# First layer norm taken from the transposed x, weight sums and the output mean moved

**Trace summary.** The page is one execution under the profiler, slowest core; times in us unless marked ns, Lnnn a source line. Parts: engine busy times, 40 slices in busy tenths (PEclk is TensorE's granted clock), DMA queues, the critical chain, the costliest instruction groups (busy, mean ns, idle before and its releaser), DMA issues.

```text
span 119.4 us, 4748 instructions
## 1 busy us (share of the span) xinstructions
PE 102.7 (86%) x2125; PEld 93.5 (78%) x2125; DVE 56.1 (47%) x137; ACT 40.9 (34%) x117; POOL 19.3 (16%) x33
## 2 busy tenths in 40 slices
PE   3999999897988979796979998992898995999880
PEld 1459989797978969796969897991796895998780
DVE  0634924414504690880006800069796835244862
ACT  4015321524322425122213476552121422771340
POOL 4005300303002920000000022221433000000200
PEclk9999999999999999999999999999999999999999
DMA  3899999999999999999999999999961000000003
GB/s 101 249 373 420 419 408 413 402 410 405 412 402 408 406 409 404 405 409 404 410 405 412 405 409 405 410 405 412 409 272 52 0 5 0 5 0 5 0 5 132
DMA packets 10323, 35.27 MB, mean 295 GB/s; under 512 B 1408, under 2 KB 1792, under 8 KB 10304
## 3 DMA queue, kind: packets, MB, share of 16 engines
q1 hardware_dynamic: 10160, 34.94, 74.4%
q10 hardware_dynamic: 144, 0.04, 0.1%
HBM read 34.58 MB, written 0.39 MB: 293 GB/s over the span
## 4 chain that ended last, share of the span: by engine, by line
PE 80%; DVE 7%; issue 7%; ACT 2%; POOL 1%; DVEq 0%; POOLq 0%
PE proj_ps L392 63%; PE mid L374 5%; DVE w_sum L685 3%; PE mid L456 2%; PE mid L545 2%; PE mid L421 2%; PE mid L430 1%; PE mid L479 1%; PE mid L439 1%; DVE x_sum L689 1%; PE turn_ps L446 1%; DVE res L742 1%; PE mid L529 1%; DVE stat L723 1%; ACT att L311 1%
## 5 line engine op out<-in xcount | busy, mean ns | idle before, releaser
L392 PE MATMUL proj_ps<-act_t,slots 128*64 128x96 f32 x768 | 35.0, 247 | 3.4 <-issue 3.4
L392 PE MATMUL proj_ps<-xn_t,slots 128*64 128x96 f32 x768 | 35.0, 247 | 2.6 <-issue 2.3
L392 PEld LDWEIGHTS proj_ps<-act_t,slots 128*64 128x64 f32 x768 | 32.9, 137 | 4.5 <-issue 4.3
L392 PEld LDWEIGHTS proj_ps<-xn_t,slots 128*64 128x64 f32 x768 | 32.7, 137 | 4.2 <-issue 3.7
L296 ACT ACTIVATE act_t<-proj_ps,small_sb 128x96 f32<-128x96 f32 x24 | 8.2, 340 | 25.2 <-PE proj_ps L392 25.2
L608 DVE COPY_PREDICATED winner<-att 96x384 f32<-96x384 uint32 x12 | 9.3, 773 | 8.2 <-ACT att L304 7.4
L392 PE MATMUL proj_ps<-out_t,slots 128*64 128x96 f32 x256 | 11.5, 246 | 1.2 <-DVE base L715 1.2
L392 PEld LDWEIGHTS proj_ps<-out_t,slots 128*64 128x64 f32 x256 | 10.9, 137 | 1.4 <-issue 1.4
L296 ACT ACTIVATE qk<-proj_ps,small_sb 128x96 f32<-128x96 f32 x16 | 5.4, 340 | 18.2 <-PE proj_ps L392 18.2
L685 DVE TENSOR_REDUCE w_sum<-slots 128x8 f32<-128x1024 f32 x8 | 9.5, 1207 | 0.0
L595 DVE TENSOR_TENSOR dst_hot<-const_sb,edges_f 128x576 bf16<-128x576 f32 x4 | 3.0, 759 | 12.6 <-PE mid L421 10.9
(11 more groups left out here) (107 smaller groups left out, 98.1 us busy)
## 6 DMA issues: line engine op xcount, KB each, us to landing
slots<-in_w_proj SPq DMA_DIRECT2D x56, 512.0 KB, 15.4
slots<-in_w_ternary SPq DMA_DIRECT2D x8, 512.0 KB, 15.5
x<-in_x SPq DMA_DIRECT2D x2, 192.0 KB, 3.0
x_t<-in_x_turned SPq DMA_DIRECT2D x1, 384.0 KB, 15.6
out<-res SPq DMA_DIRECT2D x2, 192.0 KB, 1.9
const_sb<-in_const SPq DMA_DIRECT2D x1, 160.5 KB, 4.2
edges_sb<-in_edges SPq DMA_DIRECT2D x1, 36.0 KB, 5.8
small_sb<-in_small ACTq DMA_DIRECT2D x1, 34.5 KB, 3.1
```

Source lines behind the costliest of these rows:

```text
L392: mm = nc.tensor.matmul(proj_ps[c:c + D, g % 2, 0:N], slots[:, g % SLOTS, k * P + c:k * P + c + D], operand[:, k, :], start=(k == 0), stop ...
```

**Old kernel.**

| What | us |
|---|---|
| median of 3 runs | 121.54 |
| the profiled execution's own time | 121.27 |
| its span | 119.4 |
| TensorE busy | 102.7 (86%) |
| VectorE busy | 56.1 (47%) |
| ScalarE busy | 40.9 (34%) |
| share of TensorE in the chain that ended last | 80% |
| "issue" (no wait that the profile shows) in that chain | 7% |

**Task.**

```python
q = x @ wq.T + bq;  k = x @ wk.T + bk;  v = x @ wv.T + bv      # x: layer norm of the input, 96 x 1024
q2 = q @ wiq.T + biq                                            # the same for k2, v2; 16 heads of 64
mask = ...                                                      # 96 x 96, last edge of 3072 wins, by edge type
attn = softmax(q2 @ k2.T * scale + mask)
x1 = x_in + (attn @ v2) @ wo.T + bo
...
x_int = clip(round(layernorm(x1) / act_scale), -127, 127)
out = x1 + (x_int * act_scale) @ (ternary - 1).T + bias         # layernorm: (x - mean) / sqrt(var + 1e-5)
```

**Change tried.** The input now arrives only transposed. VectorE adds its eight tiles, TensorE averages over the partitions, VectorE subtracts the mean, and the q chunks read this centred x without the division by the standard deviation. The variance is summed while they run, and VectorE multiplies the eight q chunks by 1/std as they leave PSUM, six of them from banks of their own; ScalarE then adds the bias in place. GpSimd makes the normalized x for k and v later. The sums over the output weights move to one per step of the value phase, the last two behind it; the sum of x moves ahead of the softmax reciprocals. The mean of x1 is taken behind output chunk 2 instead of in front of the end of chunks 0 and 1, and chunks 2 to 4 get their own banks. Seven keep-busy matmuls open the kernel instead of 13, and one group instead of two is primed in the last layer.

```diff
-WAIT_FOR_X = 13
+WAIT_FOR_X = 7
...
+OWN_BANK = 6
+STD_AFTER = 2
+X_PIECES = (slice(0, 2), slice(2, 5), slice(5, 8))
+
+WO_BANKS = (3, 0, 2)
...
-PRIMED = 16
+PRIMED = 8
...
+        def bank_of(g):
+            if 2 <= g < OWN_BANK:
+                return mid[:, g - 2, 0:N]
+            if WO + 2 <= g < WO + 2 + len(WO_BANKS):
+                return mid[:, WO_BANKS[g - WO - 2], 0:N]
+            return proj_ps[:, g % 2, 0:N]
...
-                sp.dma_start(x[:, h * W:(h + 1) * W], x_in[:, h * W:(h + 1) * W]).then_inc(s_x[h], 16)
-            sp.dma_start(const_sb[:], const).then_inc(s_const, 16)
+                sp.dma_start(x_t[:, 4 * h:4 * h + 4, :], x_turned[:, 4 * h:4 * h + 4, :]).then_inc(s_x[h], 16)
             for g in range(PROJ + T):
+                if g == 1:
+                    sp.dma_start(edges_sb[:], edges).then_inc(s_edges, 16)
                 if g == 2:
-                    sp.dma_start(edges_sb[:], edges).then_inc(s_edges, 16)
-                if g == 3 * T:
-                    sp.dma_start(x_t[:], x_turned).then_inc(s_x_t, 16)
+                    sp.dma_start(const_sb[:], const).then_inc(s_const, 16)
...
+                if i == 0:
+                    pool.wait_ge(s_x_rstd, 1)
+                    nc.gpsimd.tensor_tensor(xn_t[:], x_centred[:], x_rstd[:].unsqueeze(1).to_broadcast([P, T, N]),
+                                            ALU.mult).then_inc(xn_t_ready, 1)
+
+            pool.wait_ge(centred, 3)
...
+                if g < T:
+                    act.wait_ge(scaled, g + 1)
+                    nc.scalar.activation(dst, dst, ACT.Identity, bias=column(BIAS + g)).then_inc(evacuated, 1)
+                    return
...
-            act.wait_ge(s_var, 1)
-            nc.scalar.activation(ln[:, 14:15], ln[:, 13:14], ACT.Sqrt, bias=warm[0:N, 0:1]).then_inc(s_std, 1)
-
-            act.wait_ge(s_xn_turned, 1)
-            nc.scalar.activation(xn_t[:, 0:4, :], four(turn_ps[:, 0, 0:4 * N]), ACT.Copy).then_inc(xn_t_first, 1)
+            for i, tiles in enumerate(X_PIECES):
+                act.wait_ge(centred, i + 1)
+                nc.scalar.activation(x_sq[:, tiles, :], x_centred[:, tiles, :], ACT.Square).then_inc(x_squares, 1)
+            act.wait_ge(s_x_var, 1)
+            nc.scalar.activation(x_std[:], turn_ps[:, 1, 0:N], ACT.Sqrt, bias=warm[:, 0:1]).then_inc(s_x_std, 1)
...
+            pe.wait_ge(scratch_ready, 1)
+            keep_clock(WAIT_FOR_X)
             pe.wait_ge(pool_step, 1)
-            keep_clock(WAIT_FOR_X)
-            pe.wait_ge(s_const, 16)
-            for u in range(T):
-                if u % 4 == 0:
-                    pe.wait_ge(s_xn, u // 4 + 1)
-                mm = nc.tensor.transpose(turn_ps[:, u // 4, (u % 4) * N:(u % 4 + 1) * N], xn[:, u * P:(u + 1) * P],
-                                         ident[0:N, 0:N])
-                if u % 4 == 3:
-                    mm.then_inc(s_xn_turned, 1)
+            pe.wait_ge(x_summed, 4)
+            for c in range(0, P, D):
+                mm = nc.tensor.matmul(turn_ps[c:c + D, 0, 0:N], all_mean[:, 0:D], x_all[:], start=True, stop=True)
+            mm.then_inc(s_x_mean, 1)
...
-                if g >= 2:
+                if OWN_BANK <= g < T:
+                    pe.wait_ge(evacuated, g - OWN_BANK + 1)
+                if g >= T:
                     pe.wait_ge(evacuated, g - 1)
+                if g == 2 * T:
+                    pe.wait_ge(xn_t_ready, 1)
                 for k in range(T):
-                    if g == 0 and k == 0:
-                        pe.wait_ge(xn_t_first, 1)
-                    if g == 0 and k == 4:
-                        pe.wait_ge(xn_t_second, 1)
+                    if g == 0 and k in (0, 2, 5):
+                        pe.wait_ge(centred, (0, 2, 5).index(k) + 1)
                     if layer % 2 == 1 and o == 0 and k == T - 1:
                         pe.wait_ge(evacuated, g)
-                    mm = product(g, k, xn_t if layer % 2 == 0 else act_t)
+                    mm = product(g, k, act_t if layer % 2 == 1 else x_centred if layer == 0 else xn_t)
                 mm.then_inc(chunk_done, 1)
+                if g == STD_AFTER:
+                    pe.wait_ge(s_x_part, 1)
+                    for c in range(0, P, D):
+                        mm = nc.tensor.matmul(turn_ps[c:c + D, 1, 0:N], all_mean[:, 0:D], x_part[:], start=True, stop=True)
+                    mm.then_inc(s_x_var, 1)
 
             def votes(i):
                 pe.wait_ge(hot_ready, i + 1)
+                if i == 0:
+                    pe.wait_ge(evacuated, OWN_BANK)
...
-            pe.wait_ge(s_x_sum, 1)
-            mean_product(all_mean[:, 0:D], x_sum[:], True, False)
-            pe.wait_ge(s_w_mean, 1)
-            for k in range(5):
-                mean_product(w_mean_all[:, k, :], out_t[:, k, :], False, False)
             pe.wait_ge(out_t_ready, 7)
             for g in (WO, WO + 1):
                 for k in (5, 6):
                     product(g, k, out_t)
-            for k in (5, 6):
-                mean_product(w_mean_all[:, k, :], out_t[:, k, :], False, False)
             pe.wait_ge(out_t_ready, 8)
-            mean_product(w_mean_all[:, 7, :], out_t[:, 7, :], False, True).then_inc(s_mean_ps, 1)
             for g in (WO, WO + 1):
                 product(g, 7, out_t).then_inc(chunk_done, 1)
 
             for g in range(WO + 2, PROJ):
                 weights_landed(g)
-                pe.wait_ge(bank_read, g - WO - 1)
+                if g >= WO + 2 + len(WO_BANKS):
+                    pe.wait_ge(bank_read, max(2, g - WO - 1))
                 for k in range(T):
                     mm = product(g, k, out_t)
                 mm.then_inc(chunk_done, 1)
+                if g == WO + 2:
+                    pe.wait_ge(s_x_sum, 1)
+                    mean_product(all_mean[:, 0:D], x_sum[:], True, False)
+                    pe.wait_ge(s_w_mean, 1)
+                    for k in range(T):
+                        mm = mean_product(w_mean_all[:, k, :], out_t[:, k, :], False, k == T - 1)
+                    mm.then_inc(s_mean_ps, 1)
...
-            dve.wait_ge(s_x[0], 16)
-            nc.vector.bn_stats(ln[:, 0:6], x[:, 0:W])
-            dve.wait_ge(s_x[1], 16)
-            step(nc.vector.bn_stats(ln[:, 6:12], x[:, W:F]))
-            nc.vector.bn_aggr(ln[:, 12:14], ln[:, 0:12]).then_inc(s_var, 1)
+            for h in range(2):
+                dve.wait_ge(s_x[h], 16)
+                nc.vector.tensor_tensor(x_pair[:, h, :, :], x_t[:, 4 * h:4 * h + 2, :], x_t[:, 4 * h + 2:4 * h + 4, :],
+                                        ALU.add).then_inc(x_summed, 1)
+            dve.wait_ge(x_summed, 2)
+            nc.vector.tensor_tensor(x_pair[:, 2, :, :], x_pair[:, 0, :, :], x_pair[:, 1, :, :], ALU.add).then_inc(x_summed, 1)
+            dve.wait_ge(x_summed, 3)
+            nc.vector.tensor_tensor(x_all[:], x_pair[:, 2, 0, :], x_pair[:, 2, 1, :], ALU.add).then_inc(x_summed, 1)
+            dve.wait_ge(s_x_mean, 1)
+            for tiles in X_PIECES:
+                count = tiles.stop - tiles.start
+                nc.vector.tensor_tensor(x_centred[:, tiles, :], x_t[:, tiles, :],
+                                        turn_ps[:, 0, 0:N].unsqueeze(1).to_broadcast([P, count, N]),
+                                        ALU.subtract).then_inc(centred, 1)
...
+            dve.wait_ge(x_squares, 3)
+            nc.vector.tensor_reduce(x_part[:], x_sq[:].rearrange("p t n -> p n t"), AX.X, ALU.add).then_inc(s_x_part, 1)
...
+            def scale_columns(g):
+                dve.wait_ge(chunk_done, g + 1)
+                nc.vector.tensor_tensor(act_t[:, g, :], bank_of(g), x_rstd[:], ALU.mult).then_inc(scaled, 1)
...
+            dve.wait_ge(s_x_std, 1)
+            nc.vector.reciprocal(x_rstd[:], x_std[:]).then_inc(s_x_rstd, 1)
+            dve.wait_ge(s_x_rstd, 1)
+            for g in range(4):
+                scale_columns(g)
+            dve.wait_ge(pool_step, 7)
             one_hots(0)
+            for g in range(4, T):
+                scale_columns(g)
...
+            dve.wait_ge(base_x, 1)
+            nc.vector.tensor_reduce(x_sum[:], x_t[:].rearrange("p t n -> p n t"), AX.X, ALU.add).then_inc(s_x_sum, 1)
...
-            dve.wait_ge(base_x, 1)
-            nc.vector.tensor_reduce(x_sum[:], x_t[:].rearrange("p t n -> p n t"), AX.X, ALU.add).then_inc(s_x_sum, 1)
-            for j in range(3):
-                sum_weights(j)
             values_copy(0)
             for u in range(1, T):
                 values_copy(u)
                 out_copy(u - 1)
-                if u + 2 < T:
-                    sum_weights(u + 2)
-                if u + 2 == T:
-                    dve.wait_ge(sums, T)
-                    step(nc.vector.tensor_reduce(w_mean[:], w_sum[:].rearrange("p j k -> p k j"), AX.X, ALU.add))
-                    nc.vector.tensor_scalar(w_mean_all[:], w_mean[:].unsqueeze(2).to_broadcast([P, T, D]), 1.0 / F, None,
```

(76 more changed lines are left out.)

**Forecast.** TensorE was taken to set the time, holding 80% of the chain that ended last. Start 0.9 plus value phase 2.6 less second norm 1.0 gave 2.5 us saved: 119.0 us, range 117.2 to 120.5.

**Outcome.** Change in run time: -1.5%.

Over 20 executions each, the changed kernel took 119.63 us in the median (118.17 to 121.28) and the kernel before 121.13 (120.23 to 122.26): a ratio of 0.985, interval 0.9815 to 0.9883. By this ratio it is faster by 1.5%.

A forecast was written before the change was run, and what follows sets the result against it.

The forecast's parts named there:

- the earlier start: Opening on TensorE: first product begins up to 2 us earlier, partly lost to half-speed first q chunks; 0.9 us gained.
- a wait in the value phase: Value phase: TensorE's wait for a copy behind three weight sums and the sum of x goes; 2.6 us saved.
- a loss of 1.0 in the second norm: After the output chunks: squares and four conversions of 1.04 us on ScalarE make the second norm about 1 us later.
- The half-speed start: First q chunks: half speed through several costs about 2 us; with conversions costing 2 us, it ends near 122.9 us.

**Why the prediction was right, and which step was off.**

119.0 us was forecast, faster by about 2%; 119.63 was measured, with a ratio of 0.985. The side and the cause of the gain were right. Of its three terms, 0.9 us for the earlier start, 2.6 for a wait in the value phase and a loss of 1.0 in the second norm, the first brought nothing, and the other two together brought 0.4 us more than forecast. That the sum is only 0.6 us off is in part luck: the second error made up for some of the first.

The places named below follow each other on TensorE's path: the scores (products of queries and keys), the value phase up to the last weighted values (products of attention and values), the output chunks, and the root (the square root of the second norm, on ScalarE).

**The main cause, right: the late parts, as a pair.** Before, TensorE waited 2.6 us in the value phase for a copy that stood behind three sums of weights on VectorE. With the sums spread and the mean taken behind output chunk 2, and the old first layer norm kept, the kernel takes 0.979 of the time before (interval 0.972 to 0.986). Neither half does it: the sums spread alone give 0.997 (122.49 us in the median of all their executions, against 121.36), because the wait moves in front of the mean and is then 3.2 us; the mean moved alone, with its own banks, gives 0.995, because the wait of 2.6 us stays. With both, TensorE has output chunks to run while the last sums are made, and waits 0.9 us in front of the mean. From the scores to the second norm's root the traces show 47.8 us before, 47.9 with the sums alone, 47.6 with the mean alone, 45.3 with both.

**The value phase, nearly right.** It was to save 2.6 us. From the scores to the end of the last weighted values the profile went from 34.5 us (62.64 to 97.15) to 31.6 (62.72 to 94.35): 2.9 us, the wait and a little less time in which the profile shows no reason.

**The second norm, right in mechanism and size.** The sums were to end behind three output chunks and make TensorE wait about 1.2 us; it waited 0.9. Four conversions on ScalarE were then to stand between the squares and set the root about 1 us later against the last weighted values; it came 14.1 us behind their end instead of 13.3, 0.8 us later. With these conversions on GpSimd the root came 7.9 us behind the end of the mean products instead of 9.2. So the late parts brought 2.0 us in the changed kernel, where 2.6 less 1.0, or 1.6, had been put down.

**The start, wrong: the term "I count 0.9 us" of gain.** The prediction let the first product begin near 7 us instead of 9.03, allowed that the first q chunks might then run at half speed, and put a gain between the two. Both came true: the first product began at 6.83, and the first two chunks took 4.70 us instead of 2.6. The half-speed start that it named as the strongest way to no gain thus came, through two chunks, and ate the lead: the scores came at 62.72 us, where the profile of before had them at 62.64. With nine opening matmuls instead of seven, and three more between the mean and the first q chunk, these chunks took 2.92 us, the kernel took 117.47 us, ratio 0.972, and the scores came at 61.74, 1.0 us earlier than in the change; the rest of that gain comes behind the scores and isn't explained. The first weights allow a start at 6.8 us; what ate the lead is TensorE's rate there.

Whether the new start only gains nothing or costs time is open. In four traces with the old opening the scores came at 60.97 to 62.64 us, and the 13 keep-busy matmuls took between 4.48 and 5.78 us; in three traces with the new start the scores came at 62.72 to 63.00. On the mean of these (61.9 against 62.8) it loses some 0.9 us, but two of the four traces with the old opening are of the shortest execution of their kernel, so this is a rough estimate. The late parts alone had the ratio 0.979 and the whole change 0.985, which leans the same way, though the two intervals overlap a little.

The new start with the old late parts took 123.04 us, 1.7% over the time before. Its trace holds another cost: behind its wait of 2.3 us in the value phase the granted clock was 0.50 for over 2 us, and a chunk of 1.32 us took 2.30. This cost 1.6 us, about the whole difference from the trace of before; yet one execution with a mean granted clock of 1.00 still took 122.47 us. How far that, and how far the start, makes the 1.7% wasn't separated.

**What to carry to other kernels.**

Here a wait behind a chain on another engine went away only when the result that the chain makes was also needed later: spreading the work and moving its consumer were each worth next to nothing, and together 2%. When the first real work on TensorE is brought forward, keep it busy right up to that work, and look at the rate of the first chunks, not at their start. A profile is one execution: where a stage's length varies between traces, as this opening does by 1.3 us, take its usual length before subtracting from it.

**What the runs showed of the hardware.**

The opening matmuls of 512 columns ran at 0.43 us each, the lower of TensorE's two levels (1.2 of 2.4 GHz), and in four traces (of four kernels with the same opening) the 13 took 4.48, 4.94, 5.36 and 5.78 us in all: the rise to the upper level came at different points. The Trainium skill ("TensorE: Matmul & The Clock Gate", Part 1) says that the number of slow matmuls at the start varies from run to run; these traces agree.

The granted clock read 1.00 throughout the start of the changed kernel, also from 6.8 to 10.7 us, where the products came at half the later rate. It did read 0.50 at 86 to 88 us of the kernel with the new start alone, where they were as slow. And in the trace of the kernel with all conversions on GpSimd, whose start is that of the changed kernel, it read 0.50 from 8 to 11 us, where the first two chunks took 4.51 us: the same rate, once with the lower clock on record and once without. The same page of the Trainium skill (its caveats under "Seeing it yourself") calls the recorded clock events unreliable; here, too, the rate of the matmuls had to be read beside the clock.
